# POOL's later gathers and low halves listed in turn by group, and the last quarter's rows split behind product 23 in place of 22

## Chip, cores and metric

The kernel runs on all 8 cores of one Trainium2 chip. Each core takes 128 of the 1024 samples; the cores do not talk to each other. The metric is the device time of one execution in microseconds, that of the slowest core; a kernel's time is the median of several executions.

## The reference

A recommendation tower. For each sample, 39 rows of 16 floats are gathered from 39 tables (`e`, 1024 x 39 x 16). Two layers of pairwise products follow, each multiplied by a weight matrix, then three dense layers. Everything is float32:

```python
x0 = e                                                        # [B, 39, 16]
z0 = einsum('bid,bjd->bdij', x0, x0).reshape(B, D, 39 * 39)
cur0 = relu(einsum('bdk,kl->bld', z0, W0))                    # [B, 128, 16]
next_h, direct0 = split(cur0, 2, axis=1)                      # 64 and 64
z1 = einsum('bid,bjd->bdij', x0, next_h).reshape(B, D, 39 * 64)
cur1 = relu(einsum('bdk,kl->bld', z1, W1))
z = sum(concatenate([direct0, cur1], axis=1), axis=-1)
h = concatenate([z, dense_ctx], axis=1)
h = maximum(h @ W_top1 + b_top1, 0)
h = maximum(h @ W_top2 + b_top2, 0)
y = h @ W_top3
```

## The kernel before

**Blocks and groups.** A core's 128 samples are cut into five blocks: two half quarters of 256 columns (16 samples x 16 dimensions) and three quarters of 512 columns. For each block the pair products of layer 0 and of layer 1 are made in tiles of 128 rows, up to four tiles to a group. The table `GROUPS` lists the 35 groups (layer, block, part) in the order in which all engines go through them. Block 4, the last, has the groups 25 and 26 (layer 0) and 30 to 34 (layer 1). Group 22 closes layer 1 of block 2; 23, 24 and 27 to 29 are layer 1 of block 3.

**One group's way.** PE's `replicate(g)` copies the gathered values with 0/1 matrices into `rep` in PSUM (L483 for layer 0, L498 for layer 1 of the three quarters). VectorE's `product(g)` (L373) multiplies `rep` by `x_copies` or `hidden` into `z` in SBUF; for the quarters it is two instructions of two tiles each, and `prod_done` counts instructions, so `products_to(20)` is 28. PE's `weigh(g)` multiplies `z` by the weights into `acc` (L541). `z` has three places (`NZ`), so a product waits for the group three before it to be weighed (`main_done`).

**Split units.** From group 20 on, some tiles of layer 1 are multiplied in another way (`split_of`): ScalarE makes a rounded copy `z_high` (L293), another engine makes `z_low = z - z_high`, and PE adds three matmuls (L557 to L559) in place of a float32 one. Kind "p": POOL makes `z_low` (L276). Kind "f", only the last tile of a part 4 (groups 22, 29, 34): only half its rows hold data, so VectorE writes the low half over the upper rows of `z_high` (L387, in `low(g)`), and PE adds two matmuls (L553, L554).

**What orders PE.** `REP_AT` puts the copy for a later group between the tiles of `weigh`. The copy for group 24 stands in `weigh(22)` at tile 3, behind the wait for L387. The copies for 25 and 26 stand in `weigh(23)` and `weigh(24)`, each at tile 3. The copy for 25 begins with `copy(4)` (L460), the block's plain copies, which ScalarE keeps in `x_copies` (L284) for product 25. Each copy but the first waits for the product before it, since `rep` has one place.

**Gathers.** POOL issues 40 indirect DMAs (L259), ten for each quarter, each of 128 rows of 16 floats. The 30 of the later quarters each wait for a product instruction (`GATHER_AFTER`), the last for the 28th.

**The split of rows.** `split(stage)` on VectorE turns a block's gathered rows into three bf16 parts whose sum is the float32 value, and transposes them: cast (L348), subtract (L350), cast (L352), subtract (L354), transpose (L356). `split(4)` is that of the last quarter; `copy(4)` waits for it. The VectorE program goes by group:

```python
for g in range(N):
    product(g)
    if g:
        low(g - 1)
    if g in SPLIT_AFTER:
        split(SPLIT_AFTER[g])
```

Of the kernel before, what the change touches and what calls it, by code (L numbers as in the profile page):

```python
# [22 lines left out]
QUARTERS = 4  # L23
# [10 lines left out]
PER_LANE = -(-FIELDS // LANES)  # L34
# [31 lines left out]
N = len(GROUPS)  # L66
# [8 lines left out]
def pieces(g):  # L75

    n = tiles_in(g)
    return [(0, n)] if WIDTH[GROUPS[g][1]] < QCOLS else [(0, 2), (2, n)]


def split_of(g):


    layer, b, part = GROUPS[g]
    if layer == 0 or b < 2:
        return []
    if g < 20:
        return []
    if part == PAIRS - 1:
        return [(2, 3, "p"), (3, 4, "f")]  # L90
    return [(2, 4, "p")]


def products_to(g, tile=GROUP):

    before = sum(len(pieces(m)) for m in range(g))
    return before + sum(a <= tile for a, _ in pieces(g)) if tile < GROUP else before + len(pieces(g))


def units_to(g, kinds, tile=GROUP):  # L100

    before = sum(k in kinds for m in range(g) for _, _, k in split_of(m))
    return before + sum(k in kinds and a <= tile for a, _, k in split_of(g))
# [14 lines left out]
for n in (*range(5, 12), *range(28, N)):  # L118
# [3 lines left out]
GATHER_AFTER = (  # L122
    (),
# [3 lines left out]
)  # L127

SPLIT_AFTER = {1: 1, 10: 2, 16: 3, 22: 4}
DIRECT_AFTER = {12: 0, 13: 1, 19: 2, 25: 3, 31: 4}
CUR_AFTER = {14: 0, 18: 1, 27: 2, 32: 3}
LOW_W1_AFTER = {5: 0, 6: 1, 7: 2, 8: 3, 9: 4}
# [14 lines left out]
def program(nc, dense_t, rows, table, w0, w1, sel_half, sel1_half, sel, top, y):  # L149
    with ExitStack() as ctx:  # L150
# [6 lines left out]
        def sem(name):  # L157
            return ctx.enter_context(nc.semaphore(name))
# [43 lines left out]
        ids_in, rows_known, pads_done = sem("ids_in"), sem("rows_known"), sem("pads_done")  # L202
# [8 lines left out]
        rep_done, prod_done, main_done = sem("rep_done"), sem("prod_done"), sem("main_done")  # L211
# [24 lines left out]
        @block.sync  # L236
        def _(sp):
            sp.dma_start(rows_sb[:, :, :, :], rows).then_inc(ids_in, 16)
            sp.dma_start(sel_half_sb[:, :, :, :], sel_half).then_inc(sel_half_in, 16)
            sp.dma_start(w0_both[:, :, :, :], w0).then_inc(w0_in, 16)  # L240
            sp.dma_start(sel1_half_sb[:, :, :], sel1_half).then_inc(sel1_half_in, 16)
            sp.dma_start(w1_sb[:, 0, :, :], w1[:, 0, :, :]).then_inc(w1_in[0], 16)
            sp.wait_ge(rows_in[0], 16 * HALF_TURNS)
            sp.dma_start(w1_sb[:, 1:, :, :], w1[:, 1:, :, :]).then_inc(w1_in[1], 16)

            sp.wait_ge(prod_done, SEL_AFTER)
            sp.dma_start(sel_sb[:, :, :], sel).then_inc(sel_in, 16)
            sp.wait_ge(prod_done, TOP_AFTER)
            for dst, src in ((top_dir[HID:, :], dense_t), (top_sb[:, :], top)):
                sp.dma_start(dst, src).then_inc(top_in, 16)  # L250

            sp.wait_ge(mlp_act, 4)
            sp.dma_start(y, y_sb[:, :]).then_inc(y_out, 16)
            sp.wait_ge(y_out, 16)

        @block.gpsimd
        def _(pool):
            def gather(q, turn):
                pool.indirect_dma_start(  # L259
                    out=gathered[:, q, turn, :], out_offset=None, in_=table,  # L260
                    in_offset=bass.IndirectOffsetOnAxis(ap=rows_at[:, q, turn:turn + 1], axis=0))\
                    .then_inc(rows_in[q + 1 if q else turn // HALF_TURNS], 16)

            pool.wait_ge(rows_known, 1)
            for q in range(QUARTERS):
                for turn in range(PER_LANE):
                    if q:
                        pool.wait_ge(prod_done, GATHER_AFTER[q][turn])
                    gather(q, turn)
            for g in range(N):  # L270
                for a, e, kind in split_of(g):
                    if kind == "p":


                        pool.wait_ge(high_done, units_to(g, "vpf", a))
                        pool.tensor_tensor(z_low[:, g % NZ, a:e, :], z[:, g % NZ, a:e, :],  # L276
                                           z_high[:, g % NZ, a:e, :].bitcast(F32), ALU.subtract)\
                            .then_inc(low_p_done, 1)

        @block.scalar  # L280
        def _(act):
# [52 lines left out]
        def _(dve):  # L334
            def split(stage):

                half = stage < HALVES
                turns = HALF_TURNS if half else PER_LANE
                rows = gathered[:, 0, stage * turns:(stage + 1) * turns, :] if half else gathered[:, stage - 1, :, :]
                columns = x_half[:, stage, :] if half else x_parts[:, stage - HALVES, :]  # L340
                whole = rows.rearrange("p f d -> p d f")
                part = [parts[:, :, i * turns:(i + 1) * turns] for i in range(PARTS)]
                if stage == 0:
                    dve.wait_ge(pads_done, 1)
                dve.wait_ge(rows_in[stage], 16 * turns)
                if stage:
                    dve.wait_ge(x_turned, stage)
                nc.vector.tensor_copy(part[0], whole).then_inc(split_step, 1)  # L348
                dve.wait_ge(split_step, 4 * stage + 1)
                nc.vector.tensor_tensor(whole, whole, part[0], ALU.subtract).then_inc(split_step, 1)  # L350
                dve.wait_ge(split_step, 4 * stage + 2)
                nc.vector.tensor_copy(part[1], whole).then_inc(split_step, 1)  # L352
                dve.wait_ge(split_step, 4 * stage + 3)
                nc.vector.tensor_tensor(part[2], whole, part[1], ALU.subtract).then_inc(split_step, 1)  # L354
                dve.wait_ge(split_step, 4 * stage + 4)
                nc.vector.transpose(columns, parts[:, :, :].rearrange("p d c -> p (d c)")).then_inc(x_turned, 1)  # L356
# [19 lines left out]
            def low(g):  # L376
                for a, e, kind in split_of(g):
                    if kind == "v":
                        dve.wait_ge(high_done, units_to(g, "vpf", a))
                        nc.vector.tensor_tensor(z_low[:, g % NZ, a:e, :], z[:, g % NZ, a:e, :],  # L380
                                                z_high[:, g % NZ, a:e, :].bitcast(F32), ALU.subtract)\
                            .then_inc(low_v_done, 1)
                    if kind == "f":

                        dve.wait_ge(high_done, units_to(g, "vpf", a))
                        folded = z_high[HID:P, g % NZ, a, :]
                        nc.vector.tensor_tensor(folded, z[HID:P, g % NZ, a, :], folded.bitcast(F32), ALU.subtract)\  # L387
                            .then_inc(low_v_done, 1)
# [28 lines left out]
                if g in LOW_W1_AFTER:  # L417
# [269 lines left out]
```

## Time and profile before

| | |
|---|---|
| median of 3 runs | 141.8 us (141.56 to 142.35) |
| profiled execution, its own time | 141.6 us |
| its slowest core (7), first to last instruction | 139.8 us |
| the eight cores' spans | 137.5 to 139.8 us |
| busy on core 7: PE, VectorE, POOL, ScalarE | 129.9, 91.1, 67.8, 31.6 us |

Times in a trace are microseconds from the start of the core's span. PE is TensorE (PEld its weight loads), DVE is VectorE, ACT is ScalarE, POOL is GpSimd. L373 is line 373 of the kernel before. In a row of the timeline stand start, duration, engine, line, operation, what is written and read, how many instructions are merged in the row, and in brackets the idle time before it and what ended it. The span is less than the execution's own time by what lies around it, 1.8 us here.

### The profile page before, as it was taken

The page shows a single profiled execution, that of the slowest core. Times are in us where ns is not written, and L with a number is a line of the kernel's source. Part 1 is how long each engine was busy: PE and PEld are TensorE (multiplying, and loading weights), DVE is VectorE, ACT ScalarE, POOL GpSimd, SP SyncE. Part 2 cuts the span into 40 slices and gives each one's busy share as a digit, 9 for nine tenths or more (in the row PEclk, how much of TensorE's full clock was granted, in tenths as well). Part 3 has the DMA queues.
Part 4 walks back from the last instruction along what each step waited for, and adds up shares of the span by engine and source line. Part 5 has one row for each costly group of instructions (what it writes and reads, how often), then busy time and mean ns, then how long its engine had stood idle before and what let it go on. Part 6 is the DMA issues. An engine that isn't in the chain of part 4 may idle for free.

```text
span 139.8 us, 1356 instructions; the slowest of 8 cores (137.5 to 139.8 us)
## 1 busy us (share of the span) xinstructions
PE 129.9 (93%) x515; PEld 70.2 (50%) x515; DVE 91.1 (65%) x107; ACT 31.6 (23%) x52; POOL 67.8 (49%) x57
## 2 busy tenths in 40 slices
PE   5995797989999999999999898899999999999984
PEld 2441385656667633744433454365335545556572
DVE  2006555478888686696697699748797788965051
ACT  3000105603010100511003640250038224333031
POOL 0778640466645376145556870660057466664000
PEclk9999869999999999999999999999999999999999
DMA  5792810012300054000000000000000000000000
GB/s 38 208 246 56 277 35 2 2 11 21 109 5 5 5 151 169 2 5 4 4 5 5 2 0 0 0 5 0 0 0 0 0 0 0 0 5 0 2 0 0
DMA packets 2458, 4.81 MB, mean 34 GB/s; under 512 B 910, under 2 KB 1695, under 8 KB 2196
## 3 DMA queue, kind: packets, MB, share of 16 engines
q1 hardware_dynamic: 1172, 4.40, 10.8%
q0 software_dynamic: 1280, 0.33, 3.2%
q8 instruction: 4, 0.07, 0.2%
q14 instruction: 2, 0.02, 0.0%
HBM read 4.73 MB, written 0.00 MB: 34 GB/s over the span
## 4 chain that ended last, share of the span: by engine, by line
PE 74%; DVE 9%; POOL 6%; DMA 5%; issue 4%; ACT 1%; DVEq 0%; POOLq 0%
PE acc L541 46%; DVE z L373 6%; POOL gathered L259 4%; PE acc L557 4%; PE acc L559 4%; PE acc L558 4%; PE rep L483 3%; PE rep L498 3%; DMA gathered<-table,rows_at 3%; PE rep L444 3%; PE rep L467 2%; DMA rows_sb<-rows 2%; POOL z_low L276 2%; PE acc L593 1%; PE acc L566 1%
## 5 line engine op out<-in xcount | busy, mean ns | idle before, releaser
L259 POOL DMA_INDIRECT gathered<-table,rows_at x40 | 39.9, 996 | 36.1 <-DVE z L373 27.4
L373 DVE TENSOR_TENSOR z<-rep,hidden 128x1024 f32<-128x1024 f32 x40 | 47.4, 1216 | 13.2 <-PE rep L498 8.0
L541 PE MATMUL acc<-z,w_sb 128*128 128x256 f32 (+2 forms) x148 | 54.2, 491 | 0.0
L276 POOL TENSOR_TENSOR z_low<-z,z_high 128x1024 fp32r<-128x1024 f32 (+1 forms) x13 | 27.7, 2134 | 24.1 <-ACT z_high L293 24.0
L541 PEld LDWEIGHTS acc<-z,w_sb 128*128 128x128 f32 (+1 forms) x148 | 26.3, 189 | 14.5 <-issue 10.8
L541 PE MATMUL acc<-z,w_both 117*128 117x512 f32 (+1 forms) x70 | 27.8, 526 | 1.3 <-DVE z L373 1.3
L373 DVE TENSOR_TENSOR z<-rep,x_copies 117x1024 f32<-117x1024 f32 (+2 forms) x16 | 16.9, 1086 | 13.9 <-PE rep L483 7.6
L293 ACT ACTIVATE z_high<-z 128x1024 fp32r<-128x1024 f32 (+1 forms) x16 | 14.0, 894 | 42.8 <-DVE z L373 42.8
L541 PEld LDWEIGHTS acc<-z,w_both 117*128 117x128 f32 x70 | 12.9, 195 | 9.4 <-issue 5.7
L566 PE MATMUL acc<-ones 128*128 128x512 f32 x22 | 12.8, 742 | 1.5 <-DVE ones L403 1.5
L557 PE MATMUL acc<-z_high,w_high 128*128 128x512 f32 x23 | 13.9, 602 | 0.0
L559 PE MATMUL acc<-z_low,w_high 128*128 128x512 f32 x23 | 9.1, 394 | 0.0
L558 PE MATMUL acc<-z_high,w_low 128*128 128x512 f32 x23 | 9.1, 394 | 0.0
L284 ACT ACTIVATE x_copies<-acc 117x512 f32<-117x512 f32 (+1 forms) x5 | 2.6, 512 | 27.7 <-PE acc L444 20.2
L566 PEld LDWEIGHTS acc<-ones 128*128 128x128 f32 x22 | 4.8, 229 | 7.2 <-issue 5.7
L498 PEld LDWEIGHTS rep<-x_parts,sel_sb 32*128 32x128 bf16 x60 | 1.5, 90 | 11.8 <-DVE z L373 6.6
L498 PE MATMUL rep<-x_parts,sel_sb 32*128 32x512 bf16 x60 | 5.9, 384 | 1.4 <-DVE z_high L387 0.9
L557 PEld LDWEIGHTS acc<-z_high,w_high 128*128 128x128 f32 x23 | 4.3, 189 | 3.9 <-issue 2.8
L302 ACT ACTIVATE hidden<-acc 64x512 f32<-64x512 f32 (+1 forms) x5 | 2.5, 497 | 15.8 <-PE acc L541 15.8
L409 DVE TENSOR_TENSOR w_both<-w_both 117x896 f32<-117x896 f32 x1 | 1.1, 1091 | 7.6 <-DMA w_both<-w 7.6
L558 PEld LDWEIGHTS acc<-z_high,w_low 128*128 128x128 f32 x23 | 4.3, 189 | 2.8 <-issue 2.4
L483 PE MATMUL rep<-x_parts,sel_sb 128*128 128x512 bf16 x21 | 5.5, 380 | 0.0
(51 smaller groups left out, 74.5 us busy)
## 6 DMA issues: line engine op xcount, KB each, us to landing
top_sb<-top SPq DMA_DIRECT2D x1, 1028.0 KB, 5.1
w_sb<-w SPq DMA_DIRECT2D x1, 1024.0 KB, 6.0
w_both<-w SPq DMA_DIRECT2D x1, 819.0 KB
gathered<-table,rows_at POOLq DMA_INDIRECT x40, 2.5
sel_half_sb<-sel_half SPq DMA_DIRECT2D x1, 512.0 KB, 7.0
sel_sb<-sel SPq DMA_DIRECT2D x1, 416.0 KB, 3.4
w_sb<-w SPq DMA_DIRECT2D x1, 256.0 KB, 9.6
sel_half_sb<-sel_half SPq DMA_DIRECT2D x1, 192.0 KB, 9.5
```

Source lines behind the costliest of these rows:

```text
L259: pool.indirect_dma_start(out=gathered[:, q, turn, :], out_offset=None, in_=table, in_offset=bass.IndirectOffsetOnAxis(ap=rows_at[:, q, tu ...
L276: pool.tensor_tensor(z_low[:, g % NZ, a:e, :], z[:, g % NZ, a:e, :], z_high[:, g % NZ, a:e, :].bitcast(F32), ALU.subtract)\
L293: nc.scalar.activation(z_high[:, g % NZ, a:e, :], z[:, g % NZ, a:e, :], ACT.Copy)\
L373: nc.vector.tensor_tensor(z[0:rows, g % NZ, a:e, 0:width], rep[0:rows, a:e, 0:width], over_tiles(other, e - a), ALU.mult).then_inc(prod_do ...
L444: last = nc.tensor.matmul(out, sel_half_sb[:, place, sel, 0:rows], half_of(x_half[:, half, :], place), start=(place == 0), stop=(place == ...
L483: last = nc.tensor.matmul(rep[:, j, :], sel0_sb[:, c, :], x_parts[:, b - HALVES, :], start=True, stop=True)
L498: last = nc.tensor.matmul(rep[:, j, :], sel1_sb[rows, part, :], x_parts[rows, b - HALVES, :], start=True, stop=True)
L541: last = nc.tensor.matmul(out, w, z[0:k, slot, j, 0:width], start=(part == 0 and j == whole[0]), stop=(final and not split and j == whole[ ...
L557: nc.tensor.matmul(out, w1_high[:, part, j, :], z_high[:, slot, j, :], start=False, stop=False)
L558: nc.tensor.matmul(out, w1_low[:, part, j, :], z_high[:, slot, j, :], start=False, stop=False)
L559: last = nc.tensor.matmul(out, w1_high[:, part, j, :], z_low[:, slot, j, :], start=False, stop=end)
L566: nc.tensor.matmul(acc[:, 3, :], ones[:, 0:P], ones[:, :], start=True, stop=True)
```

## The change

```diff
-SPLIT_AFTER = {1: 1, 10: 2, 16: 3, 22: 4}
+SPLIT_AFTER = {1: 1, 10: 2, 16: 3, 23: 4}
...
+            def low(g):
                 for a, e, kind in split_of(g):
                     if kind == "p":
...
+            pool.wait_ge(rows_known, 1)
+            for turn in range(PER_LANE):
+                gather(0, turn)
+            later = [(q, turn) for q in range(1, QUARTERS) for turn in range(PER_LANE)]
+            for g in range(N):
+
+                while later and GATHER_AFTER[later[0][0]][later[0][1]] <= products_to(g):
+                    q, turn = later.pop(0)
+                    pool.wait_ge(prod_done, GATHER_AFTER[q][turn])
+                    gather(q, turn)
+                low(g)
```

Before, POOL's program listed all 40 gathers and then the low halves of all groups. Now it goes by group: first the later gathers whose product instruction belongs to this group or an earlier one, then the group's low half. What the gathers and low halves do, and what each waits for, is the same.

The order of instructions moves on one engine. On VectorE, before, from product 22 to product 24 (a product is two rows `z<-rep,hidden`; `z_high<-z,z_high` is the folded low half of group 22, and the five rows that end in `x_parts<-parts` are `split(4)`):

```order
L373 TENSOR_TENSOR z<-rep,hidden 128x1024 [waits main_done,rep_done]
L373 TENSOR_TENSOR z<-rep,hidden 128x1024
L348 CAST parts<-gathered 128x16x10 [waits x_turned,rows_in_4]
L350 TENSOR_TENSOR gathered<-gathered,parts 128x16x10 [waits split_step]
L352 CAST parts<-gathered 128x16x10 [waits split_step]
L354 TENSOR_TENSOR parts<-gathered,parts 128x16x10 [waits split_step]
L356 STREAM_TRANSPOSE x_parts<-parts 128x512 [waits split_step]
L373 TENSOR_TENSOR z<-rep,hidden 128x1024 [waits main_done,hid_done,rep_done]
L373 TENSOR_TENSOR z<-rep,hidden 128x1024
L387 TENSOR_TENSOR z_high<-z,z_high 64x512 [waits high_done]
L373 TENSOR_TENSOR z<-rep,hidden 128x1024 [waits main_done,rep_done]
L373 TENSOR_TENSOR z<-rep,hidden 128x1024
```

The same place with the change (line numbers are 6 higher there), from product 22 on:

```order
L379 TENSOR_TENSOR z<-rep,hidden 128x1024 [waits main_done,rep_done]
L379 TENSOR_TENSOR z<-rep,hidden 128x1024
L379 TENSOR_TENSOR z<-rep,hidden 128x1024 [waits main_done,hid_done,rep_done]
L379 TENSOR_TENSOR z<-rep,hidden 128x1024
L393 TENSOR_TENSOR z_high<-z,z_high 64x512 [waits high_done]
L354 CAST parts<-gathered 128x16x10 [waits x_turned,rows_in_4]
L356 TENSOR_TENSOR gathered<-gathered,parts 128x16x10 [waits split_step]
L358 CAST parts<-gathered 128x16x10 [waits split_step]
L360 TENSOR_TENSOR parts<-gathered,parts 128x16x10 [waits split_step]
L362 STREAM_TRANSPOSE x_parts<-parts 128x512 [waits split_step]
L379 TENSOR_TENSOR z<-rep,hidden 128x1024 [waits main_done,rep_done]
L379 TENSOR_TENSOR z<-rep,hidden 128x1024
```

The split's five instructions moved behind product 23 and the folded low half of group 22; both stand ahead of product 24 as before.

On POOL, with the change, from the first gather to the seventh low half:

```order
L259 DMA gathered<-table,rows_at 128x16 [waits rows_known]
L259 DMA gathered<-table,rows_at 128x16 x9
L259 DMA gathered<-table,rows_at 128x16 [waits prod_done] x30
L270 ISA
L270 TENSOR_TENSOR z_low<-z,z_high 128x1024 [waits high_done] x2
L270 TENSOR_TENSOR z_low<-z,z_high 128x512 [waits high_done]
L270 TENSOR_TENSOR z_low<-z,z_high 128x1024 [waits high_done] x4
```

Nothing moved: before, the same rows stand in the same order, with the low halves at L276.

## Rows read from the trace of the kernel before

**Rows 1.** The page, part 1: busy us, share of the span, instructions.

```profile
PE 129.9 (93%) x515; PEld 70.2 (50%) x515; DVE 91.1 (65%) x107; ACT 31.6 (23%) x52; POOL 67.8 (49%) x57
```

**Rows 2.** The chain of waits, 70 to 105 us: start, us, what.

```profile
76.50 2.38 POOL z_low L276
...
84.76 2.32 DVE z L373 x2
...
87.11 0.70 DVE z_high L387
```

**Rows 3.** Timeline of PE, 82 to 96 us.

```profile
82.54 0.39 PE L498 MATMUL rep<-x_parts,sel_sb 32*128 32x512 bf16 x4
...
86.54 0.40 PE L559 MATMUL acc<-z_low,w_high 128*128 128x512 f32 x1
...
87.85 0.39 PE L498 MATMUL rep<-x_parts,sel_sb 32*128 32x512 bf16 x4 [0.92 <-DVE z_high L387]
...
91.78 1.03 PE L483 MATMUL rep<-x_parts,sel_sb 128*128 128x512 bf16 x4
...
95.77 0.82 PE L483 MATMUL rep<-x_parts,sel_sb 128*128 128x512 bf16 x3
```

**Rows 4.** Windows, 92 to 132 us: length, busy us by engine, PE clock, DMA.

```profile
92.00:132.00 40.00, 40.00 (x144) 20.15 (x142) 28.80 (x26) 11.78 (x16) 19.05 (x9) 1.00 0.00 0
```

**Rows 5.** Timeline of VectorE, 79 to 95 us.

```profile
79.36 2.35 DVE L373 TENSOR_TENSOR z<-rep,hidden 128x1024 f32<-128x1024 f32 x2 [1.17 <-PE rep L498]
81.64 0.28 DVE L348 CAST parts<-gathered 128x160 bf16<-128x160 f32 x1
...
82.42 0.29 DVE L352 CAST parts<-gathered 128x160 bf16<-128x160 f32 x1
82.75 1.34 DVE L354 TENSOR_TENSOR parts<-gathered,parts 128x160 bf16<-128x160 f32 x1
...
84.76 2.32 DVE L373 TENSOR_TENSOR z<-rep,hidden 128x1024 f32<-128x1024 f32 x2
...
88.30 2.35 DVE L373 TENSOR_TENSOR z<-rep,hidden 128x1024 f32<-128x1024 f32 x2 [0.50 <-PE rep L498]
92.95 2.35 DVE L373 TENSOR_TENSOR z<-rep,x_copies 117x1024 f32<-117x1024 f32 x2 [2.29 <-PE rep L483]
```

**Rows 6.** Timeline of VectorE, 60 to 62 us: `split(3)` and product 17 behind it.

```profile
60.15 0.43 DVE L350 TENSOR_TENSOR gathered<-gathered,parts 128x160 f32<-128x160 f32 x1
60.62 0.29 DVE L352 CAST parts<-gathered 128x160 bf16<-128x160 f32 x1
60.94 0.43 DVE L354 TENSOR_TENSOR parts<-gathered,parts 128x160 bf16<-128x160 f32 x1
...
62.04 2.32 DVE L373 TENSOR_TENSOR z<-rep,hidden 128x1024 f32<-128x1024 f32 x2
```

**Rows 7.** Timeline of POOL: low halves of groups 21, 22 and 23.

```profile
79.36 2.39 POOL L276 TENSOR_TENSOR z_low<-z,z_high 128x1024 fp32r<-128x1024 f32 x1 [0.50 <-ACT z_high L293]
82.46 1.41 POOL L276 TENSOR_TENSOR z_low<-z,z_high 128x512 fp32r<-128x512 f32 x1 [0.71 <-ACT z_high L293]
88.25 2.36 POOL L276 TENSOR_TENSOR z_low<-z,z_high 128x1024 fp32r<-128x1024 f32 x1 [4.38 <-ACT z_high L293]
```

**Rows 8.** Timeline of ScalarE: high halves of groups 23 and 24.

```profile
87.11 1.06 ACT L293 ACTIVATE z_high<-z 128x1024 fp32r<-128x1024 f32 x1 [4.21 <-DVE z L373]
90.69 1.06 ACT L293 ACTIVATE z_high<-z 128x1024 fp32r<-128x1024 f32 x1 [2.52 <-DVE z L373]
```

**Rows 9.** Timelines of POOL and VectorE at 127 us, group 34.

```profile
126.99 1.27 POOL L276 TENSOR_TENSOR z_low<-z,z_high 128x512 fp32r<-128x512 f32 x1 [0.81 <-ACT z_high L293]
...
127.46 1.35 DVE L387 TENSOR_TENSOR z_high<-z,z_high 64x512 fp32r<-64x512 f32 x1 [1.22 <-ACT z_high L293]
```

**Rows 10.** PE's row at 14.90 us; the windows view, 17.5 to 21 us.

```profile
14.90 0.40 PE L444 MATMUL acc<-x_half,sel_half_sb 128*117 128x256 bf16 x2 [2.38 <-DVE x_half L356]
...
17.50:21.00 3.50, 3.50 (x16) 2.91 (x16) 1.82 (x5) 0.00 (x0) 1.63 (x2) 0.70 0.12 33
```

More of the change, by code:

```diff
@@ L262, in gather @@
                     .then_inc(rows_in[q + 1 if q else turn // HALF_TURNS], 16)
[L264 to L270, printed above, removed]
+            def low(g):
                 for a, e, kind in split_of(g):
```

## The prediction

> A group's number is its place in GROUPS; its product is what VectorE writes into z, its copy the PE matmuls that fill rep for it. Times are us from the start of the profiled core's span.
>
> **What bounds the kernel now.** The page's busy shares come first: PE works 93% of the span, no other engine above 65% [rows 1]. A change on VectorE or POOL counts only where PE stands and waits. The chain of waits says where this is near the change: it runs through POOL's low half of group 20, and later through VectorE: product 23, group 22's folded low half (L387), then the copy for group 24 on PE [rows 2]. PE's own row of that copy shows 0.92 us of idle time released by L387 [rows 3]. After that PE has work without a gap: 40.00 busy of 40.00 us from 92 to 132 [rows 4]. So a microsecond lost or won by 98 us stays until the end.
>
> Why L387 is late there: VectorE ends product 22 at 79.36 + 2.35 = 81.71, then splits the last quarter's rows (L348 to L356) and starts product 23 at 84.76 [rows 5], though its copy was ready at 82.54 + 0.39 = 82.93 [rows 3]. The split stands before work that PE waits for. One of its steps was stretched: L354 took 1.34 us [rows 5] and 0.43 us in the split before [rows 6].
>
> **The change, part by part.**
>
> POOL's program: costed at 0. The new loop asks before each group's low half for the gathers whose product number is reached. The last gather waits for product instruction 28, and products_to(20) is 28, group 20 being the first that has a low half. So all 30 later gathers are issued before any low half, as before; the order of POOL's rows is the same row for row. Nothing hides this edit: it has no effect.
>
> The split behind product 23, step by step:
> 1. Product 23 starts when its copy is there, about 82.95 in place of 84.76, and ends (2.32 us [rows 5]) at 85.27. Group 22's L387 follows at 85.30 and ends (0.70 us [rows 2]) at 86.0. PE then does not wait for it: the idle 0.92 us before the copy for group 24 goes.
> 2. The split follows at about 86.0. In the undisturbed split L352, L354 and the next product are 0.47, 0.79 and 1.89 behind L350 [rows 6]; L350 is 0.31 behind L348 (0.78 from L348 to L352 [rows 5], less 0.47). So L350 runs from 86.31 to 86.74, L352 from 86.78, L354 from 87.10, and product 24 could start at 88.2, hardly before its 88.30 of now [rows 5]. The copy for group 24 is ready by then.
> 3. POOL's low half of group 23, though, comes at the same time. ScalarE's high half starts as product 23 ends, and POOL 88.25 - 87.11 = 1.14 later [rows 7, 8]: now at 85.30 + 1.14 = 86.44, in the middle of L350, and 2.36 us long [rows 7]. Today it starts at 88.25, when the split has long ended.
> 4. What such a meeting costs is in two places. L354 started 0.29 behind a POOL low half that ended at 82.46 + 1.41 = 83.87, and ended at 84.09 [rows 5, 7]. L387 of group 34 started 0.47 behind one that ended at 128.26, took 1.35 us and ended at 128.81 [rows 9], against 0.70 us alone [rows 2]. Both are tensor_tensors with two inputs in SBUF, and both lasted until POOL was done. Products, whose one input is in PSUM, are not stretched: product 24 runs 2.35 us beside POOL's 2.36 us [rows 5, 7].
> 5. So at least L354 waits POOL out. POOL cannot start under L350, which holds it until 86.74; its 2.36 us, less 0.1, end at 89.0 (beside the cast L352, 0.25 us of overlap lengthened its row by 0.14 only, see 6). Low end: only L354 waits. From L354 to the next product it is 1.10 us [rows 6], less 0.2 (L354 ended 0.22 behind POOL and not 0.43): product 24 at 89.9, 1.6 late. Middle: L352 waits too, 1.42 us from it to the product [rows 6]: 90.2, 1.9 late. High end: POOL gets in ahead of L350, ends at 86.44 + 2.36 = 88.8, and 1.89 us follow: 90.5, 2.2 late.
> 6. I take the middle: POOL's row that began beside the cast L352 took 1.41 us [rows 5, 7], where the 128x512 one of group 34 took 1.27 [rows 9]. So cast and POOL do hinder each other. Against it stands the cast L348, which began 0.11 before a low half ended and took 0.28 us, no more than the cast L352 undisturbed, 0.29 [rows 5, 6, 7]; that is a short overlap, and for it the low end stays.
>
> The Trainium skill bears on step 6: its page "SBUF — State Buffer", section "Who interferes with whom", says that a cast can take both VectorE ports and then excludes GpSimd as a two-input tensor_tensor does, the later one waiting for the earlier to end. By that rule the sum would be the middle value; by the L348 row alone, the low end, 0.3 less.
>
> What PE makes of it: the copy for group 25 waits for product 24, which ends at 90.2 + 2.35 = 92.55; now it starts at 91.78 [rows 3]. PE, some 0.9 ahead after step 1, stands idle there for about 1.8 us. That is not the final loss. Product 25 comes behind ScalarE's work on product 24 (high half at 90.69 [rows 8], product 25 at 92.95 [rows 5]), so it is 1.9 late as well: start 94.85. Now it ends at 92.95 + 2.35 = 95.30, and the copy for group 26 starts at 95.77 [rows 3]: with 0.04 for the handing over, a slack of 0.43. Loss: 1.9 - 0.4 = 1.5 us. Bounds: 1.6 - 0.4 = 1.2 and 2.2 - 0.4 = 1.8. Behind that PE is full [rows 4] and takes nothing back. Sum: the profiled execution took 141.6 us (span 139.8), so **141.6 + 1.5 = 143.1 us**, between 142.8 and 143.4. The median shown, 141.8, is 0.2 above that execution, so a median of the changed kernel could read up to 143.3; all cores show the same pattern, so the slowest moves with them.
>
> **The rivals.**
>
> VectorE keeps its place (faster). The steps of the split follow each other by 0.04 us; if POOL, asking at 86.44 under L350, is let in only behind L354, the split takes its normal 2.2 us, product 24 starts at 88.2, 0.1 earlier than now, and the copy for group 26 goes 0.1 + 0.4 = 0.5 earlier: 141.1 us. The point that decides is whether POOL starts by 87.1. Against it: POOL asked for its turn under L352 at 82.46, and L354, 0.04 behind L352's end, had to wait [rows 5, 7]; so a waiting POOL goes in between. For it: there the instruction in front was a cast, here it is a tensor_tensor. 10%. The same page of the skill says that whichever starts first holds the shared ports for its whole instruction; if that hold reached over the gaps, this rival would be its result.
>
> Half a meeting (no change by measurement). If product 23 starts later than I have it (the copy's end is modelled) POOL moves with it, so this alone doesn't help. But if POOL's hold on L352 and L354 is only part of its 2.36 us, product 24 is late by 0.4 to 1.0, and the slack of 0.4 leaves 0 to 0.6: 141.6 to 142.2 us. Against it: both meetings lasted to POOL's end. 12%.
>
> The change doesn't do what it says. For POOL's half this is certain, as worked out. For the split it cannot be: VectorE's rows are in another order.
>
> A clock fall on top (slower still). PE's granted clock was 0.70 from 17.5 to 21 us on this core, so part of it ran at 1.2 and not 2.4 GHz, some us after PE had been idle for 2.38 us [rows 10]; 3.5 x 0.30 = 1.0 us more would give 144.1. The idle time here is shorter, and behind 92 us the row of the stretch has it at 1.00 [rows 4]. 3%.
>
> **How the numbers follow.** A measurement of this kernel can tell about 0.5%, 0.7 us, from no change: faster means under 141.1, slower over 142.5. Forecast, 75%: all slower. Half a meeting, 12%: same. VectorE keeps its place, 10%: 141.1, half faster, half same. Clock, 3%: slower. That gives 0.05 faster, 0.17 same, 0.78 slower; since the bounds of the forecast and the slack each rest on differences of a few tenths, I move 0.03 from slower to faster and same: 0.06, 0.19, 0.75. The forecast's own range is 142.6 to 143.6 with the spread of the runs; taken down over most of the half meeting and up for part of the clock case: 141.5 to 143.8.
>
> **What would show it.** Right: POOL's rows in unchanged order; product 23 starting as its copy ends, about 1.8 earlier; no idle before the copy for group 24; the split's L350 to L354 taking some 2 us more than undisturbed beside a POOL row of group 23; 1.5 to 2 us of PE idle before the copy for group 25; product 25 later by as much as product 24. Wrong: L352 and L354 at 0.29 and 0.43 us, or POOL's low half of group 23 starting behind L354; or PE idle elsewhere behind 98 us, which would show that the stretch is not closed.

## The result, and the profile after

The changed kernel took 143.91 us, median of 22 runs; the kernel before, 142.17 us, also of 22. These medians count slowed executions too, eight of the changed kernel's 22; its other 14 have a median of 143.6 us, and every ratio in this document goes by such undisturbed executions alone. The ratio is 1.0103, with a 95% interval of 1.0081 to 1.0125: 1.5 us slower (1.2 to 1.8). The profiled execution took 143.53 us, its slowest core 141.7 us.

The page, part 1, of the changed kernel (busy us, share of the span, instructions), against [rows 1]:

```profile
span 141.7 us, 1356 instructions; the slowest of 8 cores (139.3 to 141.7 us)
...
PE 130.2 (92%) x515; PEld 69.9 (49%) x515; DVE 92.4 (65%) x107; ACT 31.6 (22%) x52; POOL 67.4 (48%) x57
```

PE does the same work and its span is longer: time went to waiting. VectorE's busy sum rose by 1.3 us with the same 107 instructions, so some of them got longer. Its timeline shows which. The profiled core here is core 3; product 22 starts at 79.71, against 79.36 in [rows 5], so 0.35 is to be taken off every time to compare. Line numbers are 6 higher.

```profile
79.71 2.35 DVE L379 TENSOR_TENSOR z<-rep,hidden 128x1024 f32<-128x1024 f32 x2 [1.18 <-PE rep L504]
83.34 2.36 DVE L379 TENSOR_TENSOR z<-rep,hidden 128x1024 f32<-128x1024 f32 x2 [1.27 <-PE rep L504]
85.72 0.69 DVE L393 TENSOR_TENSOR z_high<-z,z_high 64x512 fp32r<-64x512 f32 x1
86.44 0.30 DVE L354 CAST parts<-gathered 128x160 bf16<-128x160 f32 x1
86.78 0.44 DVE L356 TENSOR_TENSOR gathered<-gathered,parts 128x160 f32<-128x160 f32 x1
87.26 2.29 DVE L358 CAST parts<-gathered 128x160 bf16<-128x160 f32 x1
89.59 0.42 DVE L360 TENSOR_TENSOR parts<-gathered,parts 128x160 bf16<-128x160 f32 x1
90.05 0.71 DVE L362 STREAM_TRANSPOSE x_parts<-parts 128x512 bf16<-128x512 bf16 x1
90.68 2.32 DVE L379 TENSOR_TENSOR z<-rep,hidden 128x1024 f32<-128x1024 f32 x2
95.29 2.35 DVE L379 TENSOR_TENSOR z<-rep,x_copies 117x1024 f32<-117x1024 f32 x2 [2.29 <-issue]
```

Product 23 starts right behind its copy. Then the second cast, 0.29 us when undisturbed [rows 6], takes 2.29. POOL's timeline has the reason beside it, the low halves of groups 22, 23 and 24, against [rows 7]:

```profile
82.81 1.28 POOL L270 TENSOR_TENSOR z_low<-z,z_high 128x512 fp32r<-128x512 f32 x1 [0.71 <-ACT z_high L299]
86.86 2.53 POOL L270 TENSOR_TENSOR z_low<-z,z_high 128x1024 fp32r<-128x1024 f32 x1 [2.77 <-ACT z_high L299]
94.16 2.37 POOL L270 TENSOR_TENSOR z_low<-z,z_high 128x1024 fp32r<-128x1024 f32 x1 [4.77 <-ACT z_high L299]
```

POOL's instruction starts under the split's first subtract (86.78 to 87.22), takes 0.16 us more than its usual 2.37 and ends at 89.39; the cast ends 0.16 behind it. The subtract after it is undisturbed. The meeting of [rows 5, 7] is gone: group 22's low half takes 1.28 us and not 1.41.

PE's timeline, against [rows 3]: the copies for groups 24, 25 and 26.

```profile
87.22 0.39 PE L504 MATMUL rep<-x_parts,sel_sb 32*128 32x512 bf16 x4
...
93.05 1.04 PE L489 MATMUL rep<-x_parts,sel_sb 128*128 128x512 bf16 x4 [1.77 <-DVE z L379]
...
94.63 1.88 PE L547 MATMUL acc<-z,w_sb 128*128 128x512 f32 x4
96.58 0.50 PE L563 MATMUL acc<-z_high,w_high 128*128 128x512 f32 x1
...
97.70 0.82 PE L489 MATMUL rep<-x_parts,sel_sb 128*128 128x512 bf16 x3
```

The 0.92 us of idle time before the copy for 24 is gone, and 1.77 us stand before the copy for 25. The copy for 26 starts 97.70 - 0.35 = 97.35, 1.58 behind the 95.77 of before. The windows view shows idle time in the first window, and 0.22 us in the forty behind it.

```profile
91.00:94.00 3.00, 1.23 (x7) 0.57 (x6) 2.00 (x2) 0.97 (x1) 0.00 (x0) 1.00 0.00 0
94.00:134.00 40.00, 39.78 (x141) 19.68 (x139) 28.76 (x26) 12.08 (x17) 19.21 (x9) 1.00 0.00 0
```

These idle times don't add up to the loss, 1.77 + 0.22 - 0.92 = 1.07 and not 1.58, since the ends of matmuls are modelled and a wait can lie under them. The starts show it. The copy for 24 comes 0.98 earlier than before, that for 25 comes 0.92 later and that for 26 1.58 later. From the copy for 25 to that for 26 it is 4.65 us, 3.99 before. Most of the 0.66 us more is two waits of PE: for POOL's low half of group 24, which ends at 96.53, 0.05 before L563 starts, and for product 25, which ends at 97.64, 0.06 before the copy.

**A finer measure for the experiments.** Single runs scatter by some tenths and more, and the slowest core is often one on which PE's clock fell near the start, as in [rows 10] (it then shows 0.988 for the whole span); which cores these are differs from run to run. A stretch of the trace is free of this: from the start of product 20 to that of product 27, on each of the eight cores. Before it is 26.60 to 26.69 us; with the change 28.22 to 28.28, 1.6 more. From product 27 to the span's end it is 40.3 to 40.4 in both. All the loss lies in the stretch.

### The profile page after: what moved, and what is told of

The parts are those of the page before. It is cut to its first block and busy times, and to the rows that moved or that the text cites. A ratio compares the mean times of both kernels' runs of the same rounds, so it can differ in the third digit from the quotient of the medians.

```text
span 141.7 us, 1356 instructions; the slowest of 8 cores (139.3 to 141.7 us)
## 1 busy us (share of the span) xinstructions
PE 130.2 (92%) x515; PEld 69.9 (49%) x515; DVE 92.4 (65%) x107; ACT 31.6 (22%) x52; POOL 67.4 (48%) x57
## 5 line engine op out<-in xcount | busy, mean ns | idle before, releaser
L259 POOL DMA_INDIRECT gathered<-table,rows_at x40 | 39.4, 984 | 36.9 <-DVE z L379 27.8
L563 PE MATMUL acc<-z_high,w_high 128*128 128x512 f32 x23 | 13.7, 598 | 0.1
L563 PEld LDWEIGHTS acc<-z_high,w_high 128*128 128x128 f32 x23 | 4.3, 189 | 4.3 <-issue 2.8
```

The source lines that it names most:

```text
L259: pool.indirect_dma_start(out=gathered[:, q, turn, :], out_offset=None, in_=table, in_offset=bass.IndirectOffsetOnAxis(ap=rows_at[:, q, tu ...
L563: nc.tensor.matmul(out, w1_high[:, part, j, :], z_high[:, slot, j, :], start=False, stop=False)
```

## The experiments

The stretch's values below are the lowest and the highest of the eight cores, in us. The theory at this point: the cast of the moved split waits out POOL's low half of group 23. Its rivals: POOL's new loop costs something, or the split's new place costs by itself.

**Each edit alone.** First POOL's new loop with the split behind product 22:

```diff
-SPLIT_AFTER = {1: 1, 10: 2, 16: 3, 23: 4}
+SPLIT_AFTER = {1: 1, 10: 2, 16: 3, 22: 4}
```

> POOL's program goes by group, the split stays behind product 22. Theory (the edit has no effect, all loss is from the split): 0 against the kernel before, within its noise of about 0.4 us; product 24 some 3.5 us behind product 23's start as before, VectorE's L358 (second cast of the split) about 0.3 us. Rival (POOL's new loop costs something, e.g. between gathers and low halves): half or more of the 1.5 us, POOL's low half of group 20 starting more than 0.1 us behind its last gather's end.

Ratio 1.0018 (0.9976 to 1.0061), stretch 26.60 to 26.70: as before. In its trace POOL's first low half follows its last gather at once (its row begins 0.12 us behind the gather's end; in the kernel before it was 0.11), and the split's rows are those of before:

```profile
84.72 0.30 DVE L358 CAST parts<-gathered 128x160 bf16<-128x160 f32 x1
85.05 1.33 DVE L360 TENSOR_TENSOR parts<-gathered,parts 128x160 bf16<-128x160 f32 x1
```

Then the other edit alone, on the kernel before:

```diff
-SPLIT_AFTER = {1: 1, 10: 2, 16: 3, 22: 4}
+SPLIT_AFTER = {1: 1, 10: 2, 16: 3, 23: 4}
```

> POOL's program as before, the split behind product 23. Theory: all of the change's loss, +1.5 us (1.2 to 1.8) against the kernel before; the second cast (L352) takes about 2.3 us beside POOL's low half of group 23, PE idle about 1.8 us before the copy for group 25. Rival (POOL's new loop is to blame): 0.

Ratio 1.0131 (1.0097 to 1.0165), stretch 28.23 to 28.29, and in its VectorE and PE timelines:

```profile
86.69 2.28 DVE L352 CAST parts<-gathered 128x160 bf16<-128x160 f32 x1
...
92.47 1.04 PE L483 MATMUL rep<-x_parts,sel_sb 128*128 128x512 bf16 x4 [1.77 <-DVE z L373]
```

The split's move is the whole change. Left: is it the place, or the meeting?

**The meeting taken away by leaving out POOL's work.** Both kernels multiply group 23's last two tiles in float32, like the first two; the split stands behind product 22 in the one and behind 23 in the other.

```diff
-    if g < 20:
+    if g < 20 or g == 23:
         return []
```

> Group 23's two tiles are multiplied in float32, with no high and low halves: ScalarE's and POOL's work of this group goes, six matmuls of three passes become two float32 tiles (PE about 0.16 us more a tile). The split stays behind product 22. Both theories: +0.3 us (0 to +0.5) against the kernel before. It is the partner of the next run.

> The same without high and low halves of group 23, and the split behind product 23, so that no POOL low half runs beside the split. Theory (the loss is POOL's low half holding the second cast): the split takes 2.2 us again, product 24 starts about when it does now, and PE is 0.5 us earlier at the copy for group 26: -0.5 us against the kernel before (-0.2 to -0.9), 0.8 us under its partner with the split behind product 22. Rival (the place of the split itself costs, as product 24 and 25 come behind it): +1.5 us over its partner.

Split behind 22: ratio 1.0072 (1.0042 to 1.0102), stretch 26.95 to 27.01, 0.3 more, the size expected of PE's added work. Split behind 23: ratio 1.0028 (0.9992 to 1.0063), stretch 26.23 to 26.27, 0.4 less than the kernel before and 0.73 less than its partner. With POOL silent the late place is the better one:

```profile
86.79 0.29 DVE L358 CAST parts<-gathered 128x160 bf16<-128x160 f32 x1
87.12 0.42 DVE L360 TENSOR_TENSOR parts<-gathered,parts 128x160 bf16<-128x160 f32 x1
87.58 0.71 DVE L362 STREAM_TRANSPOSE x_parts<-parts 128x512 bf16<-128x512 bf16 x1
88.21 2.31 DVE L379 TENSOR_TENSOR z<-rep,hidden 128x1024 f32<-128x1024 f32 x2
```

The expected -0.5 us against the kernel before did not show in the total. In both kernels of this pair 40.7 to 40.8 us lie between product 27 and the span's end, 0.4 more than in any other kernel here; the last rows of the two traces stand at the same distances, and the extra lies behind the write of the output. Why is open. It is the same in both, so the comparison within the pair holds.

**The meeting taken away by a wait.** All the work is done, but POOL may start group 23's low half only behind the split:

```diff
 pool.wait_ge(high_done, units_to(g, "vpf", a))
+if g == 23:
+    pool.wait_ge(x_turned, 5)
```

> The changed kernel, in which POOL's low half of group 23 also waits for the split's transpose, so that it cannot run beside it. The stretch from product 20's start to product 27's is 26.65 us before and 28.25 with the change. Theory (the loss is the second cast waiting for POOL's low half): the second cast takes 0.3 us, the split 2.2 us, product 24 starts as early as before; POOL's low half comes as late as in the kernel before, so PE waits for it some 1 us at group 23's third tile, and the stretch is 26.6 (26.2 to 26.8): 1.5 us taken back, 0 against the kernel before. Rival (the place of the split itself costs): 28.2 or more.

Stretch 26.83 to 26.92: 1.4 of the 1.6 us come back, with the split in its late place and all the work done. Its rows, VectorE, POOL and PE:

```profile
87.01 0.29 DVE L360 CAST parts<-gathered 128x160 bf16<-128x160 f32 x1
...
88.67 2.35 POOL L272 TENSOR_TENSOR z_low<-z,z_high 128x1024 fp32r<-128x1024 f32 x1 [4.83 <-DVE x_parts L364]
...
91.07 0.50 PE L565 MATMUL acc<-z_high,w_high 128*128 128x512 f32 x1 [0.94 <-POOL z_low L272]
```

It is 0.2 above the kernel before and 0.03 to 0.12 outside the expected range: POOL now starts by the transpose, 9.21 us behind product 22's start, not 8.89 as in [rows 5, 7]. PE waits for it, 0.94 us. The total, ratio 1.0057 (1.0028 to 1.0085), is 0.8 us above the kernel before; the stretch explains 0.2 of it, the rest is not found in the profiled execution.

**How long a hold lasts.** Group 23's halves made tile by tile, so POOL's one instruction of 2.4 us becomes two:

```diff
+    if g == 23:
+        return [(2, 3, "p"), (3, 4, "p")]
     return [(2, 4, "p")]
```

> The changed kernel, with group 23's high and low halves made tile by tile: POOL's 2.4 us instruction becomes two of 1.3 us, the first asked for some 0.4 us earlier. Theory (POOL holds VectorE's steps for one whole instruction, and the waiting engine goes first at its end): two steps of the split are stretched by about 1 us each in place of one by 2.0, and the stretch (28.25 with the change) stays within 27.9 to 28.4. Rival (a hold counts by overlap in time, not by instruction): the same sum, but one step stretched by the whole of it. Rival (only long POOL instructions hold): 26.1.

Ratio 1.0152 (1.0093 to 1.0212), stretch 28.31 to 28.36. VectorE's timeline, and POOL's two instructions:

```profile
87.80 1.42 DVE L356 CAST parts<-gathered 128x160 bf16<-128x160 f32 x1
89.25 1.39 DVE L358 TENSOR_TENSOR gathered<-gathered,parts 128x160 f32<-128x160 f32 x1
90.68 0.30 DVE L360 CAST parts<-gathered 128x160 bf16<-128x160 f32 x1
...
87.79 1.28 POOL L272 TENSOR_TENSOR z_low<-z,z_high 128x512 fp32r<-128x512 f32 x1 [2.36 <-ACT z_high L301]
...
89.03 1.33 POOL L272 TENSOR_TENSOR z_low<-z,z_high 128x512 fp32r<-128x512 f32 x1
```

Two steps are stretched, each to 0.15 or 0.28 us behind the end of one POOL instruction: 89.07 and 90.36. So each hold lasts to the end of one POOL instruction. The cast does not wait for POOL's second instruction, and the subtract behind it does. Cutting the work up did not help, since VectorE's next step met the next piece.

**Both sides of it avoided.** The three steps that fit into VectorE's wait for the copy for group 23 stay behind product 22; the last subtract and the transpose go behind product 23 and the folded low half of group 22.

```diff
-            def split(stage):
+            def split(stage, steps=5):
...
+                if steps != 2:
...
+                if steps == 3:
+                    return
...
-                    split(SPLIT_AFTER[g])
+                    split(SPLIT_AFTER[g], 3 if g == 22 else 5)
+                if g == 23:
+                    split(4, 2)
```

> The split in two parts: cast, subtract, cast behind product 22, where VectorE waits for the copy for group 23 anyway, and the last subtract and the transpose behind product 23 and group 22's folded low half, ahead of POOL's low half of group 23. Theory: product 23 starts as its copy ends, no step of the split is stretched (last subtract 0.43 us, before POOL asks, by only some 0.1 us), PE waits neither before the copy for group 24 nor for 25: the stretch 26.65 becomes 25.6 (25.5 to 25.8), -1.0 us or -0.7% against the kernel before. If POOL comes first after all, the last subtract is held for 2 us and the stretch is about 28. Rival (PE's wait before the copy for 24 is bought back by another, product 25's): 26.2.

Ratio 0.9938 (0.9911 to 0.9966), 140.87 us at the median: faster than both kernels. Stretch 25.62 to 25.67, 1.0 less than before.

```profile
82.36 0.29 DVE L353 CAST parts<-gathered 128x160 bf16<-128x160 f32 x1
82.93 2.36 DVE L376 TENSOR_TENSOR z<-rep,hidden 128x1024 f32<-128x1024 f32 x2 [0.28 <-PE rep L503]
85.32 0.69 DVE L390 TENSOR_TENSOR z_high<-z,z_high 64x512 fp32r<-64x512 f32 x1
86.04 0.44 DVE L357 TENSOR_TENSOR parts<-gathered,parts 128x160 bf16<-128x160 f32 x1
86.52 0.71 DVE L359 STREAM_TRANSPOSE x_parts<-parts 128x512 bf16<-128x512 bf16 x1
...
86.46 2.37 POOL L276 TENSOR_TENSOR z_low<-z,z_high 128x1024 fp32r<-128x1024 f32 x1 [2.65 <-ACT z_high L293]
```

The last subtract ends at 86.48, and POOL's row begins at 86.46: there is nothing to spare, and less than the 0.1 us expected. Neither is stretched, nor is the transpose beside POOL. Under the cast before product 23 POOL's low half of group 22 still begins, but no two-input step stands right behind it; product 23, which reads one input from PSUM, takes its usual 2.36 us. PE is busy from 86 us on:

```profile
86.00:132.00 46.00, 46.00 (x168) 23.44 (x167) 32.54 (x32) 14.07 (x20) 21.58 (x10) 1.00 0.00 1
```

**The split later still**, behind product 24, on the kernel before:

```diff
-SPLIT_AFTER = {1: 1, 10: 2, 16: 3, 22: 4}
+SPLIT_AFTER = {1: 1, 10: 2, 16: 3, 24: 4}
```

> The whole split behind product 24 and before product 25, POOL's program as before. Theory: product 24 starts at once with its copy, so no wait there; the split ends as POOL's low half of group 24 asks, so it is hardly stretched; but the plain copies and the copy for group 25 on PE wait for the transpose, some 1.3 us of idle. Stretch 26.9 (26.6 to 27.2), +0.3 us against the kernel before; if the last subtract meets POOL's low half of group 24 after all, 2 us more. Rival (lateness of the split is what costs in the change): more than 28.25.

Ratio 1.0045 (1.0010 to 1.0080), stretch 27.06 to 27.12, 0.45 more than before and 1.2 less than with the change. No step is stretched: POOL's low half of group 24 starts 0.11 behind the last subtract's start. PE waits for the transpose:

```profile
90.82 0.42 DVE L354 TENSOR_TENSOR parts<-gathered,parts 128x160 bf16<-128x160 f32 x1
...
90.93 2.48 POOL L276 TENSOR_TENSOR z_low<-z,z_high 128x1024 fp32r<-128x1024 f32 x1 [1.96 <-ACT z_high L293]
...
91.27 0.71 DVE L356 STREAM_TRANSPOSE x_parts<-parts 128x512 bf16<-128x512 bf16 x1
...
92.04 0.43 PE L460 MATMUL acc<-x_parts,sel_sb 128*117 128x512 bf16 x1 [1.23 <-DVE x_parts L356]
```

A split that is yet one product later costs less than the changed kernel's: lateness alone is not what the change pays for.

## Why the prediction was right

The forecast was 143.1 us, 1.5 above the profiled execution, in a stated range of 141.5 to 143.8. Measured were 1.5 more (1.2 to 1.8). The 143.6 us of the result lies in the range; the plain median, 143.91, is 0.1 above it, beside a kernel before of 142.17, where the forecast started from 141.8. By its steps, with 0.35 taken off the times after:

- POOL's program, 0: shown by the run with it alone, stretch 26.60 to 26.70.
- Product 23 from 82.95, L387 no longer waited for: 82.99; no idle before the copy for group 24, which comes 0.98 earlier (some 0.9 forecast).
- POOL's low half of group 23 asks at 86.44, under the first subtract: its row begins at 86.51. It was to end at 89.0 and ended at 89.04.
- Which steps wait: the middle value had the second cast and what follows wait, the low end only the last subtract. The trace after shows the cast at 2.29 us, held to 0.16 behind POOL's end. The row of L348 in [rows 5], a cast that began 0.11 before POOL's end and took its normal time, did not speak against it: with one tile at a time the same cast began with POOL's instruction and took 1.42 us. The Trainium skill's page "SBUF — State Buffer", section "Who interferes with whom", says that a cast can take both VectorE ports and then excludes GpSimd. The trace agrees, with 2.29 us for the cast beside POOL.
- Product 24 at 90.2, 1.9 late: 90.33, 2.0 late. Product 25 as late as product 24: 94.94, 1.99 late.
- PE idle about 1.8 before the copy for group 25: 1.77.
- The slack of 0.43 between product 25 and the copy for group 26: the copy came 1.58 late, so 0.41 were taken up. Behind it nothing is given back: from product 27 on both kernels take 40.3 to 40.4 us.
- Not in the forecast: PE also waits for POOL's low half of group 24, just before that copy. It changes nothing in the sum, as the copy waits for product 25 in any case, which ends 1.1 us later than this low half.

The rival in which VectorE keeps its place fell by the same rows: POOL got in between two VectorE instructions 0.04 us apart. Half a meeting fell too: the hold lasted to POOL's end in every kernel that has one. A clock fall in this place was seen in no profile: the rows from 91 us on have it at 1.00.

The change also took away a meeting that the kernel before has, with 0.9 us of L354 ahead of product 23, and made a longer one. In the two-part split neither holds a step of VectorE.

## What to carry to other kernels

Before moving a step on VectorE, lay its new time beside GpSimd's timeline: a step that was free of GpSimd in its old place may wait out a whole GpSimd instruction in its new one. Here the casts, 0.29 us alone, were held as the two-input subtracts were, for up to 2.29 us. Work that only fills a wait need not move as a whole: here three of five steps fitted the wait before a product, and the other two went behind it. And a loss upstream is not the loss at the end; find the next place where the engines meet with slack (here 0.4 us) and take that off.

## What was not expected of the hardware

- In each of these meetings the engine that had been waiting went next, which no run tests by itself: POOL, whose row began 0.04 us into a cast [rows 5, 7] and 0.08 us into a subtract, ran ahead of VectorE's next instruction, which stood 0.04 us behind. Some 0.1 to 0.2 us of an overlap cost nothing: POOL's row grew by 0.16 us where it began 0.36 before the subtract's end, by 0.14 for 0.25 under the cast [rows 5, 7], and by 0.11 for 0.31 under the last subtract with the split behind product 24.
- The transposes were not held: 0.71 us beside POOL in the two-part kernel, and 0.71 us without POOL in the kernel before.
- The kernels that leave out group 23's halves have a span 0.4 us longer behind the output's write; no cause found.
